# Last attention: a bias ahead of a column copy, the output bias in later rounds, one scaling behind the first maximum

## The diff under test

The fourth query bias is added before the column copy of the second half, and the fourth square is taken before ScalarE's copy. GpSimd adds the output bias to x behind the subtractions of tiles 2 and 4, and no longer between its two scalings and behind tile 2. VectorE scales the second half's rows behind the first maximum; TensorE turns them in round 2 instead of round 1, into banks 7 and 6 instead of 2 and 3, and the flips no longer wait for the copies of these columns. The third and fourth key blocks are set in rounds 1 and 3 instead of 0 and 2.

```diff
--- before.py
+++ after.py
@@ -3198,6 +3198,10 @@
         k.x_ready = [[s["x_added"].at(i + 1)] for i in range(NT)]
 
 
+
+AGAIN3 = (7, 6)
+
+
 def q_scaled(s, i):
 
     half, c = divmod(i, HALF)
@@ -3251,8 +3255,6 @@
                 ins = pe.matmul(bank[4][:, cs], soft.pt[i % 2][:, pr, :], k.l3_v[:, b, cs], start=True, stop=True)
             ins.then_inc(*s["mixed"].one())
         if 0 <= r - 3 < NT:
-            on.wait_ge(*s["q_cols_v"].at(2))
-            on.wait_ge(*s["q_cols_a"].at(2))
             soft_flip_tensor(k, s, soft, r - 3, (2, 3), s["powered"].at(r - 2))
         if r < NT:
             b = r // TPB
@@ -3264,8 +3266,12 @@
                 pe.matmul(bank[j][:], m.qcol[:, j, r * P:(r + 1) * P],
                           m.kblock[:, b, j, :, :].rearrange("p h s -> p (h s)"), start=True, stop=True).then_inc(
                     *s["scored"].one())
-        if r == 1:
-            turn_half_tensor(k, again, 1, m.qrow, [[q_scaled(s, n)] for n in range(NT)])
+        if r == 2:
+            for n in range(HALF, NT):
+                on.wait_ge(*q_scaled(s, n))
+            for j in range(DC):
+                turns(k, [(bank[AGAIN3[j]][:, c * P:(c + 1) * P], m.qrow[:, HALF + c, j * P:(j + 1) * P])
+                          for c in range(HALF)]).then_inc(*s["again_turned"].one())
 
 
 def layer3_attention_vector(k, m, s):
@@ -3289,7 +3295,8 @@
 
     def columns(half):
         on.wait_ge(*s["again_turned"].at(half * DC + 1))
-        v.tensor_scalar(m.qcol[:, 0, half * BANK:(half + 1) * BANK], k.bank[half * DC][:], k.l3["nq"][:, 0:1], None,
+        src = k.bank[AGAIN3[0] if half else 0][:]
+        v.tensor_scalar(m.qcol[:, 0, half * BANK:(half + 1) * BANK], src, k.l3["nq"][:, 0:1], None,
                         ALU.mult).then_inc(*s["q_cols_v"].one())
 
     def block(b):
@@ -3304,8 +3311,8 @@
     bias(1)
     norm_rows_vector(k, s, 1, k.x, k.rows)
     bias(2)
+    bias(3)
     half_cols_vector(k, s, k.cols, 1)
-    bias(3)
     mean(0)
     block(0)
     bias(4)
@@ -3316,7 +3323,6 @@
     bias(7)
     block(1)
     mean(1)
-    scale(1)
     for r in range(NT + 6):
         if r >= 6:
             i = r - 6
@@ -3336,9 +3342,11 @@
         if r < NT:
             on.wait_ge(*s["score_copied"].at(2 * (r + 1)))
             soft_top_vector(k, s, soft, r)
-        if r == 1:
+        if r == 0:
+            scale(1)
+        if r == 2:
             columns(1)
-        if r in (0, 2):
+        if r in (1, 3):
             block(2 + r // 2)
 
 
@@ -3353,16 +3361,17 @@
 
     def columns(half):
         on.wait_ge(*s["again_turned"].at(half * DC + 2))
-        a.activation(m.qcol[:, 1, half * BANK:(half + 1) * BANK], k.bank[half * DC + 1][:], ACT.Copy,
+        src = k.bank[AGAIN3[1] if half else 1][:]
+        a.activation(m.qcol[:, 1, half * BANK:(half + 1) * BANK], src, ACT.Copy,
                      scale=k.l3["nq"][:, 1:2]).then_inc(*s["q_cols_a"].one())
 
     on.wait_ge(*k.l3_in)
     square(0)
     norm_rows_scalar(k, s, 1, k.x, k.rows, k.x_ready)
-    square(1)
-    square(2)
+    for i in range(1, HALF):
+        square(i)
     half_cols_scalar(k, s, k.cols, 1)
-    for i in range(3, NT - 1):
+    for i in range(HALF, NT - 1):
         square(i)
     columns(0)
     square(NT - 1)
@@ -3409,12 +3418,11 @@
     norm_moments_pool(k, s, 1)
     norm_rows_pool(k, s, 1, k.x, k.rows, k.x_ready)
     scale(0)
-    add_bias(0)
     scale(1)
     for i in range(NT):
         soft_shift_pool(k, s, m.soft, i)
-        if i == 2:
-            add_bias(1)
+        if i in (2, 4):
+            add_bias(i // 2 - 1)
 
 
 SLOTS = 6
```

## The program it belongs to

```python
def rms_norm(x, w, eps=EPS):
    xf = x.astype(jnp.float32)
    y = xf * jax.lax.rsqrt(jnp.mean(xf * xf, axis=-1, keepdims=True) + eps)
    return y.astype(x.dtype) * w
def linear(x, w, b):
    return jnp.einsum('blc,oc->blo', x, w) + b
...
q = rms_norm(linear(x, q_w, q_b), norm_q_w).reshape(B, L, NH, HD)
...
img_x = attention(q, k_img, v_img)   # softmax(q k / sqrt(16)) v
txt_x = attention(q, k, v)           # no keys here: the context is 64 long
out = (txt_x + img_x).reshape(B, L, DIM)
return linear(out, o_w, o_b)
...
x = x + _L3_xattn_ref(_layernorm(x, axis=-1), ctx_2048, ...)
```

## Baseline

| | us |
|---|---|
| median of 3 | 1244.16 |
| lowest, highest | 1243.08, 1248.52 |
| the profiled execution's own time | 1243.21 |
| its span in the profile | 1241.9 |
| TensorE busy in the span | 1024.7 (83%) |
| VectorE busy | 803.3 (65%) |
| ScalarE busy | 619.0 (50%) |
| GpSimd busy | 537.9 (43%) |

### Profiler output for the unedited kernel

One profiled execution on the slowest core, in us unless ns is written; L12 is line 12 of the kernel. 1 busy time (PEld: TensorE's weight loads), 2 busy tenths in 40 slices (PEclk: granted clock), 3 DMA queues, 4 the chain that ended last, 5 costly groups with the idle time before them and its releaser, 6 DMA issues. The chain is left out here.

```text
span 1241.9 us, 18014 instructions
## 1 busy us (share of the span) xinstructions
PE 1024.7 (83%) x5931; PEld 817.9 (66%) x5931; DVE 803.3 (65%) x1989; ACT 619.0 (50%) x1740; POOL 537.9 (43%) x558
## 2 busy tenths in 40 slices
PE   5957997098965897669999999999999988877794
PEld 2533554055754776568889888989888767666583
DVE  3775222265545687888888888788878588754243
ACT  1432443002122122779887978888888542542252
POOL 1523476335442354325455455445533155522253
PEclk9979899588986899779999999999999899996997
DMA  9111698400000001201011010101000070022574
GB/s 379 56 53 36 176 225 196 106 1 1 1 13 14 13 1 66 96 1 56 4 53 56 2 56 1 56 1 56 2 22 1 1 235 1 2 75 110 182 263 148
DMA packets 46348, 87.43 MB, mean 70 GB/s; under 512 B 9776, under 2 KB 30288, under 8 KB 44592
## 3 DMA queue, kind: packets, MB, share of 16 engines
q1 hardware_dynamic: 38880, 73.41, 17.9%
q0 software_dynamic: 7376, 12.87, 4.6%
HBM read 67.11 MB, written 18.08 MB: 69 GB/s over the span
## 5 line engine op out<-in xcount | busy, mean ns | idle before, releaser
L2935 POOL TENSOR_TENSOR a_p<-a_p,a_tot 128x128 f32<-128x128 f32 x64 | 51.0, 815 | 206.3 <-DVE a_tot L2547 206.3
L200 PE MATMUL bank<-a_w_high,a_in 128*128 128x128 f32 (+1 forms) x512 | 123.9, 284 | 7.9 <-DVE a_in L2147 6.2
L200 PE MATMUL bank<-a_w_low,a_in 128*128 128x128 f32 (+1 forms) x512 | 120.0, 281 | 0.0
L200 PEld LDWEIGHTS bank<-a_w_high,a_in 128*128 128x128 f32 x512 | 98.7, 193 | 10.5 <-issue 4.8
L200 PEld LDWEIGHTS bank<-a_w_low,a_in 128*128 128x128 f32 x512 | 98.9, 193 | 0.0
L2598 DVE TENSOR_REDUCE a_top<-bank 128x2 f32<-128x512 f32 (+1 forms) x96 | 56.9, 601 | 32.2 <-PE bank L2400 19.7
L2769 ACT ACTIVATE a_qn<-bank,a_q_shift,a_q_rstd 128x128 f32<-128x128 f32 x128 | 48.4, 462 | 41.6 <-POOL a_q_shift L256 41.6
L2576 DVE TENSOR_SCALAR a_qn<-bank,a_qk_minus,a_qk_rstd 128x128 f32<-128x128 f32 x192 | 64.1, 403 | 6.4 <-POOL a_qk_rstd L253 3.4
L2400 PE MATMUL bank<-a_kt,a_qt 128*128 128x256 f32 x256 | 66.0, 403 | 0.0
L200 PE MATMUL bank<-a_proj_high,a_catq 128*128 128x256 f32 x256 | 63.9, 288 | 1.0 <-issue 1.0
L1058 ACT ACTIVATE swi_gated<-bank 128x128 f32<-128x128 f32 (+1 forms) x87 | 24.0, 275 | 80.0 <-PE bank L200 64.2
(11 more groups left out here) (435 smaller groups left out, 3183.7 us busy)
## 6 DMA issues: line engine op xcount, KB each, us to landing
expert<-in_experts SPq DMA_DIRECT2D x42, 384.0 KB
f_expert<-in_experts SPq DMA_DIRECT2D x23, 384.0 KB, 7.0
third_shelf<-in_groups SPq DMA_DIRECT2D x8, 1024.0 KB, 6.3
third_shelf<-in_groups SPq DMA_DIRECT2D x8, 512.0 KB, 4.1
f_xs<-l_zero SPq DMA_DIRECT2D x1, 3999.0 KB, 19.0
l_expert<-in_experts SPq DMA_DIRECT2D x10, 384.0 KB
f_got<-f_xs SPq DMA_DIRECT2D x6, 516.0 KB, 8.3
l_weights<-in_l SPq DMA_DIRECT2D x1, 2784.0 KB, 21.3
```

Of the source, the lines that this page charges most:

```text
L200: ins = pe.matmul(out, lhs, rhs, start=start and n == 0, stop=stop and n == len(pairs) - 1, skip_group_check=shared)
L2935: g_.tensor_tensor(cross_probs(m, ti), cross_probs(m, ti), over(m.tot[n % 2][:, first:first + HPG], SC), ALU.mult).then_inc(*s["cross_weig ...
```

## Expected

At the last attention's start the path to the query columns, then VectorE up to the first output row, were taken as bounds; 2.1 + 0.9 + 2 - 3 = 2 us, called 2.6: 1241.6 us, range 1238.0 to 1244.8.

## Timing with the edit

Run time stayed within half a per cent, up by 0.24%.

| | median us | runs | lowest to highest |
|---|---|---|---|
| before | 1245.63 | 39 | 1241.23 to 1251.27 |
| changed | 1248.21 | 39 | 1243.23 to 1254.32 |

The ratio changed to before is 1.0024, 95% interval 1.0014 to 1.0034: the change makes the kernel about 3 us slower (1.7 to 4.2). The profiled execution of the changed kernel took 1247.73 us, its span is 1246.3 us.

What follows compares the result with a forecast made beforehand.

Steps and rivals of the forecast that it cites:

- The terms of the forecast: Last attention's start: 2.1 us from the first scaling, 0.9 from the mean, 2 behind the first maximum, minus 3 for second scaling.
- the 0.6 us on top: Added to the summed 2 us as "a little more if the order is kind", giving the forecast gain of 2.6 us.
- the forecast 2 us: First output row of the last attention about 2 us earlier, from 5 - 3; the gain should last to the end.
- The gains of the first half: Before the scores: moving GpSimd's bias addition frees the first scaling, about 2.1 us; the first mean comes some 0.9 us earlier.
- The row of VectorE's work: VectorE's gapless work from first maximum to first output row: nothing removed, second scaling added beside GpSimd's first subtraction, 3 us.
- a second collision: GpSimd's first bias addition in its new place and VectorE's fourth key block may collide once more, costing part; no size given.
- The step that failed: After the first output row, about 2 us earlier, TensorE fills its rounds, so the 2 us should last to the end.
- The rival that was named: Bias additions back to back with subtractions hold both key blocks and the scaling; first output row 2 us later, 1246 us.
- the right collision: The rival's: x's bias back to back with GpSimd's subtractions, holding key blocks and scaling for a whole GpSimd instruction each.

## Afterwards

### Why the prediction was wrong

Forecast was 1241.6 us, a gain of 2.6 us, in a range up to 1244.8; measured was 1248.21 us, 3 us slower than before by the ratio. The terms of the forecast add up to 2.0 us; the 0.6 us on top had no row behind them.

The stage, here as above, is the last attention, from GpSimd's power for the second half's norm to the last output matmul. A flip is TensorE's turning of one tile of probabilities.

**The main cause.** With the changed order TensorE waits 4.8 us in one piece for the first output row, and 0.5 us behind its restart its granted clock falls to half, for 6.8 us. The same 220 matmuls then take 35.7 us and not 32.3. These 3.4 us are more than the 2.3 us by which the row came earlier. With five unused matmuls put into that wait and nothing else moved, the clock stayed at full and the stage fell from 64.8 to 61.5 us, 2.3 us less than before: without the fall of the clock the forecast 2 us do last to the end of the stage. The kernel took 1241.89 us then, 0.9957 of before, where the changed one takes 1.0024.

**The gains of the first half came, and a part of them by luck.** Freed from the bias addition the first scaling took 0.87 us instead of 3.19 (2.1 us were forecast, 2.3 measured), and GpSimd's power of the first mean started 1.0 us earlier (0.9 were forecast). The scores were to start 3.5 us earlier, though these two terms add up to 3.0. They started 4.1 us earlier (8.74 us behind the start of the stage against 12.83), and 1.2 us of that come from something the prediction has no term for: between the turns of the queries and the scores TensorE ran at half clock before, behind a wait of 2.7 us, and at full clock after. The first maximum came 5.5 us earlier (5 were forecast).

**The row of VectorE's work was right.** The second scaling beside a subtraction was put at 3 us and took 2.51. The fourth key block was said to risk a second collision: it took 4.08 us, 1.1 more than before, since GpSimd's addition and subtraction ran back to back beside it. With the addition moved one tile on it took 2.98 us. From the first maximum to the first output row VectorE so took 17.2 us and not 13.7. The row was forecast 2 us earlier; it was ready 2.0 us and turned 2.3 us earlier (1.6 to 2.6 us against all three traces of before).

**The step that failed** is the sentence that TensorE fills its rounds from the first output row on, so that the 2 us last to the end. It treated TensorE's rounds as having a fixed length. Before, TensorE waited 2.7 us ahead of the turns of the queries and 2.8 us ahead of the first flip, and its clock fell there as well. But that was ahead of the first output row, where VectorE is the bound: in one of three traces of before the clock stayed at full behind the second wait, and the row was turned 30.6 us behind the start instead of 31.4 and 31.6, so by these traces a half clock there costs about 1 us. From the first turn of an output row on TensorE is busy for 31.9 of 32.4 us, and it ran at full clock there in all three traces of before. The change took the early waits away and gathered the waiting ahead of that turn, so the half clock now lies where TensorE is the bound and costs 3.4 us. Moving the fourth key block behind the output row left 0.8 us of the wait, a stage of 57.9 us at full clock and a kernel at 0.9978 of before: the two parts of the loss, a late row and the clock behind the wait for it, are both tied to this place.

**The rest of the loss lies behind the stage, as far as is known.** The stage is 1.0 us longer than in the first trace of before (1.0 to 1.8 against all three), the kernel 3 us. Nothing was changed behind the stage, but the trace took 137.8 us there at a mean clock of 0.79; the three traces of before took 131.6 to 137.6 us at 0.85 to 0.78. How much this part weighs shows the run with the output bias one tile later: its stage is 1.7 us shorter than before, and the kernel was 3.4 us slower (ratio 1.0027). When six unused matmuls were put into TensorE's idle time of 7.0 us behind the stage, in both orders, the changed kernel gained 2.6 us, the one before nothing, and both took 1245.4 us. That supports the clock behind the stage as the rest of the difference. It is not a clean measurement: the interval of that comparison is about 2 us to either side. Five of six traces with the changed order or a variant of it ran the router's narrow matmuls at half clock, and one of three of before; that is too few to show that the order decides it, and if it does, how was not found.

**The rival that was named** had the first output row 2 us later and the kernel at 1246 us. It named the right collision and the wrong direction of the row: the row came earlier, and the time was lost behind it.

### What to carry to other kernels

When a wait is taken off TensorE, look for where it waits next, and which engine is the bound behind that place. Waits of 2.7 to 2.8 us brought the clock down here as well as the one of 4.8 us; ahead of VectorE's row of work that cost about 1 us, ahead of TensorE's full rounds 3.4 us, more than the earlier row had saved. Before the first result that TensorE waits for, put only what that result needs; work needed a round later, such as a block of keys, goes behind it. VectorE work with both inputs in SBUF, and scalings in SBUF, do not belong beside a run of GpSimd instructions (4.08 us for a key block that takes 1.28 us without them).

### What the runs showed of the hardware

- After the wait of 4.8 us the granted clock was at 0.5, which is 1.2 GHz, from 0.5 us behind the restart of the work for about 6.8 us; 16 mixing matmuls took 3.25 us there and 1.87 us at full clock. Before the change it fell to 0.5 at waits of 2.74 us (in all three traces) and of 2.7 to 2.8 us ahead of the first flip (in two of three). The Trainium skill says in "TensorE: Matmul & The Clock Gate", section "What's actually happening", that a gate passes half or all of the clock by how busy the engine has been recently. By that rule work without use in the wait should keep the clock up, and the run with five such matmuls agrees: 1.00 throughout the stage.
- Work that nobody reads made the kernel faster: 5 matmuls of 0.86 us each, 8.4 us gained. An f32 matmul of 128x512 shows as two passes of 0.43 us.
- Behind the stage TensorE is idle for 7.0 us in each unfilled trace, and yet the 32 narrow matmuls after it take either 3.7 or 6.7 us. The same kernel showed both, and its traces differ by 6 us behind the stage (131.6 and 137.6 us). What decides it was not found; with six unused matmuls in the idle time it was 3.7 us in both orders.
- GpSimd's elementwise instructions hold VectorE up by kind. Key blocks (two inputs in SBUF) took 1.28 us without a long one beside them and 2.98 to 4.08 us with it, the scaling of three tiles 0.87 and 2.51 to 3.19 us; the maximum over 128x1024 took 1.16 us with the bias addition beside it and 1.2 without. "GPSIMD Engine Reference" of the Trainium skill, section "8. Key points", says that the two share their SBUF interfaces, with contention for VectorE instructions in a two-port mode or with two SBUF inputs. For the key blocks the trace agrees; in which mode the scaling runs no run here shows.
